# Joint expert tiles for two batches: 39 tiles in three lists in place of 23 and 23

## The diff under test

Rows of both batches go into one DRAM buffer with a region of 2048 rows for each expert, so that each expert has begun tiles only once: 39 tiles. The three routing parts (batch 0, half of batch 1, the other half) each make a list of the row at which each tile begins: 9 tiles full from the first part alone, 8 more that are full with the second, and the 22 that remain. TensorE reads these rows for its expert numbers, where it read packed words before; the DMA queue of SyncE reads them for its row loads. Counts are taken over all tokens so far, and the list steps of VectorE run on one partition, in several places of the routing and of the first four tiles. The batch's whole output is complete later: batch 0 after 31 tiles, with its combining behind the last tile. The write of zeros to the buffer becomes one of 17408 rows of 516 bytes, where it was 8,192 + 1,024 rows and 2,944 rows. In the diff below, the removed list functions of VectorE and their calls in the first tiles are left out; they stand in the kernel before. Eleven matmuls that kept TensorE busy after the last logits are gone.

```diff
-ST = K * N // P + E - 1
-SLOT_TILES = NB * ST
+def full_tiles(rows):
+    return -(-(rows - E * (P - 1)) // P)
+PARTS = [(0, NT), (NT, NT + GT), (NT + GT, TILES)]
+SLOT_TILES = NB * K * N // P + E - 1
+WAVES = [0, full_tiles(K * N), full_tiles(K * (N + GW)), SLOT_TILES]
+WAVE_TILES = [WAVES[k + 1] - WAVES[k] for k in range(3)]
+FIRST_DONE = WAVES[2] + K * N // P + E - 1 - WAVES[1]
 XR = D + 1
-CHUNKS = [[(0, 1), (1, 4), (4, 10), (10, ST)], [(0, 2), (2, 4), (4, 8), (8, 14), (14, ST)]]
-REGION = N
+CHUNKS = [[(0, 1), (1, 4), (4, 9)], [(9, 10), (10, 12), (12, 17)], [(17, 18), (18, 21), (21, 25), (25, 31), (31, SLOT_TILES)]]
+REGION = NB * N
+REGION_BITS = REGION.bit_length() - 1
+UNUSED = E * REGION // P
 REGION_ROWS = E * REGION + E * P
-ZERO_RUNS = 12
+ZERO_RUNS = 17
 ZERO_RUN = REGION_ROWS * XR // P // ZERO_RUNS
-PARTS = [(0, 0, NT), (1, 0, GT), (1, GT, NT)]
 LOGITS = [GB - 1, GB, GB + 1]
-HALF = 12
 WARM_UP = 17
-STAY_WARM = {("OT", 3): 10, ("X2", 2): 4, ("LG", 2): 12, ("R", 1): 5, ("X2", 3): 2, ("LG", 3): 11}
+STAY_WARM = {("OT", 3): 10, ("X2", 2): 4, ("LG", 2): 12, ("R", 1): 5, ("X2", 3): 2}
 Y_PLACES = 26
+PLACED = [0, SLOT_TILES - Y_PLACES, FIRST_DONE, SLOT_TILES]
...
-        rows_in = [a[:, 0:ST * XR].rearrange("p (t d) -> p t d", d=XR) for a in lo_of]
+        first_rows, last_rows = [a[:, 0:n * XR].rearrange("p (t d) -> p t d", d=XR)
+                                 for a, n in zip(lo_of, (WAVES[2], WAVE_TILES[2]))]
...
-        second = rows_of[0][:, 0, :, :]
+        second = xn[:, 0:NT, 0:D]
...
-            eng.wait_ge(y_placed[b][0], 16 * HALF)
-            eng.wait_ge(y_placed[b][1], 16 * (ST - HALF))
+            for k in range(NB + b):
+                eng.wait_ge(y_placed[k], 16 * (PLACED[k + 1] - PLACED[k]))
...
-                    sp.wait_ge(zero_ready, 1)
-                    sp.dma_start(xs_tiles, zero[:].unsqueeze(1).to_broadcast([P, ST, XR])).then_inc(xs_zeroed[0], 16)
                     sp.wait_ge(zeros_ready, 1)
                     sp.dma_start(xs_flat, zeros.unsqueeze(1).to_broadcast([P, ZERO_RUNS, ZERO_RUN])
-                                 ).then_inc(xs_zeroed[1], 16)
-            drained(sp, ("AV", 2))
-            sp.wait_ge(scattered[0], 16 * K * NT)
-            for k, (a, z) in enumerate(CHUNKS[0]):
-                sp.dma_start(rows_in[0][:, a:z, :], xs_tiles[:, a:z, :]).then_inc(rows_loaded[0][k], 16)
-            sp.wait_ge(table_ready, NB)
-            _, first = nc.values_load_multi_w_load_instructions(
-                first_row[0:1, 0:ST], engines=[mybir.EngineType.SP], min_val=0, max_val=REGION_ROWS - P,
-                skip_runtime_bounds_check_because="the table counts at most 23 tiles")
-            drained(sp, ("AV", 3))
-            sp.wait_ge(scattered[1], 16 * K * NT)
-            for k, (a, z) in enumerate(CHUNKS[1]):
-                for t in range(a, z):
-                    sp.dma_start(rows_in[1][:, t, :], xs[1][bass.ds(first[t], P), :]).then_inc(rows_loaded[1][k], 16)
+                                 ).then_inc(xs_zeroed, 16)
+            for wave in range(3):
+                sp.wait_ge(table_ready, wave + 1)
+                _, first = nc.values_load_multi_w_load_instructions(
+                    first_row[0:1, WAVES[wave]:WAVES[wave + 1]], engines=[mybir.EngineType.SP], min_val=0,
+                    max_val=REGION_ROWS - P,
+                    skip_runtime_bounds_check_because="the table names a tile of a region or an unused one")
+                drained(sp, ("AV", 3 if wave == 2 else 2))
+                sp.wait_ge(scattered[wave], 16 * K * (PARTS[wave][1] - PARTS[wave][0]))
+                for a, z in CHUNKS[wave]:
+                    for t in range(a, z):
+                        sp.dma_start(rows_in(t), xs[bass.ds(first[t - WAVES[wave]], P), :]).then_inc(rows_loaded[a], 16)
...
-            def scatter(b, tokens):
-                for part, (of, first, _) in enumerate(PARTS):
-                    if of == b and tokens.start == first:
-                        pool.wait_ge(slots_ready, part + 1)
-                        pool.wait_ge(xs_zeroed[b], 16)
-                for t in tokens:
-                    pool.wait_ge(again_ready, GB * b + t // GT + 1)
+            def scatter(part, tokens):
+                if tokens.start == PARTS[part][0]:
+                    pool.wait_ge(slots_ready, part + 1)
+                    pool.wait_ge(xs_zeroed, 16)
+                for i in tokens:
+                    b, t = divmod(i, NT)
+                    pool.wait_ge(again_ready, i // GT + 1)
                     for k in range(K):
-                        src = xn_again[b][:, t, :] if k == 1 else xn[:, b * NT + t, :]
+                        src = xn_again[b][:, t, :] if k == 1 else xn[:, i, :]
                         nc.gpsimd.indirect_dma_start(
-                            xs[b][:, :], bass.IndirectOffsetOnAxis(ap=slots[:, b, k, t:t + 1], axis=0),
-                            src, None).then_inc(scattered[b], 16)
-            def place_outputs(b):
-                pool.wait_ge(dest_ready, b + 1)
-                for t in range(ST):
-                    i = b * ST + t
-                    pool.wait_ge(y_ready, i + 1)
+                            xs[:, :], bass.IndirectOffsetOnAxis(ap=slots[:, b, k, t:t + 1], axis=0),
+                            src, None).then_inc(scattered[part], 16)
+            def place_outputs(wave):
+                pool.wait_ge(dest_ready, wave + 1)
+                for t in range(WAVES[wave], WAVES[wave + 1]):
+                    pool.wait_ge(y_ready, t + 1)
                     nc.gpsimd.indirect_dma_start(
-                        placed[b][:, :], bass.IndirectOffsetOnAxis(ap=dest[:, i:i + 1], axis=0),
-                        y[:, i % Y_PLACES, :], None).then_inc(y_placed[b][t // HALF], 16)
+                        placed[:, :], bass.IndirectOffsetOnAxis(ap=dest[:, t:t + 1], axis=0),
+                        y[:, t % Y_PLACES, :], None).then_inc(y_placed[sum(t >= z for z in PLACED[1:3])], 16)
...
-            scatter(1, range(0, GT))
-            scatter(1, range(GT, NT))
-            for b in range(NB):
-                place_outputs(b)
+            scatter(1, range(*PARTS[1]))
+            scatter(2, range(*PARTS[2]))
+            for wave in range(3):
+                place_outputs(wave)
...
+            def place(part):
+                first, end = PARTS[part]
+                b, a, n = first // NT, first % NT, end - first
+                wait_misc(dve, ("R", part))
                 dve.wait_ge(sg_ready, NB)
+                bank = misc(("R", part))
+                slot = bank[:, 0:n * E].rearrange("p (t e) -> p t e", e=E)
+                link(nc.vector.tensor_tensor(prod[:, :, 0:n, :], hot[:, :, a:a + n, :],
+                                             slot.unsqueeze(1).to_broadcast([P, K, n, E]), ALU.mult))
+                link(nc.vector.tensor_reduce(slotf[:, :, 0:n], prod[:, :, 0:n, :], AXX, ALU.add))
+                nc.vector.tensor_scalar(slots[:, b, :, a:a + n], slotf[:, :, 0:n], float(E * REGION - 1), None,
                                         ALU.min).then_inc(slots_ready, 1)
+                nc.vector.tensor_copy(counts[:, part, :], bank[0:1, n * E:n * E + E]).then_inc(bank_free(("R", part)), 1)
+                drained(dve, ("R", part))
+            region_tile = c[0:1, C_EIGHTH:C_EIGHTH + E]
+            def tiles_counted(out, part, first, op):
+                most_tiles = PARTS[part][1]
+                cmp = compare[:, 0:E * most_tiles].rearrange("p (e n) -> p e n", n=most_tiles)
+                full = c[0:1, C_J + first:C_J + first + most_tiles].unsqueeze(1).to_broadcast([1, E, most_tiles])
+                link(nc.vector.scalar_tensor_tensor(
+                    out=cmp, in0=full, scalar=float(P),
+                    in1=counts[:, part, :].unsqueeze(2).to_broadcast([1, E, most_tiles]), op0=ALU.mult, op1=op))
+                link(nc.vector.tensor_reduce(out, cmp, AXX, ALU.add))
+            def whole_tiles(out, part):
+                tiles_counted(out, part, 1, ALU.is_le)
+            def begun_tiles(out, part):
+                tiles_counted(out, part, 0, ALU.is_lt)
+            def ends_of(q):
+                cmp = compare[:, 0:E * E].rearrange("p (e f) -> p e f", f=E)
+                link(nc.vector.tensor_tensor(cmp, tiles_q[:, q:q + E].unsqueeze(1).to_broadcast([1, E, E]),
+                                             c[0:1, C_UP_TO:C_UP_TO + E * E].rearrange("p (e f) -> p e f", f=E), ALU.mult))
+                link(nc.vector.tensor_reduce(ends_q[:, q:q + E], cmp, AXX, ALU.add))
+            def pass_ends(n, q):
+                link(nc.vector.tensor_tensor(ends_passed[:, 0:n * q].rearrange("p (j q) -> p j q", q=q),
+                                             ends_q[:, 0:q].unsqueeze(1).to_broadcast([1, n, q]),
+                                             c[0:1, C_J:C_J + n].unsqueeze(2).to_broadcast([1, n, q]), ALU.is_le))
+            def steps_passed(n, q):
```

(211 more changed lines are left out.)

169 lines of the change are left out of this document (45 added, 124 removed).

## The computation

```python
x = x + attn(layernorm(x), W_spin, b_spin, W_global, W_J, beta)   # x: (2, 1024, 128)
# the mixture, over all 2048 tokens, E, K, D, H = 8, 2, 128, 256
scores = softmax(x @ gate_w.T)
top_scores, sel = top_k(scores, 2)
order = argsort(sel.T.reshape(-1), stable=True)
y = silu(x_sorted @ w1[e]) * (x_sorted @ w3[e]) @ w2[e]           # rows sorted by expert
out = zeros.at[tok_sorted].add(y * scores_sorted[:, None])
```

## Baseline

| | |
|---|---|
| time, median of 3 runs | 198.38 us (198.24 to 199.33) |
| time of the profiled execution | 198.1 us |
| span of the profile | 196.2 us |
| busy: TensorE / VectorE / ScalarE / GpSimd | 171.4 / 135.7 / 102.6 / 119.4 us |
| mean granted TensorE clock | 0.969 |
| share of the chain that ended last: TensorE / VectorE / DMA | 67% / 18% / 5% |

### Its profile

One profiled execution on the slowest core, in us unless ns is written; L12 is line 12 of the kernel. 1 busy time (PEld: TensorE's weight loads), 2 busy tenths in 40 slices (PEclk: granted clock), 3 DMA queues, 4 the chain that ended last, 5 costly groups with the idle time before them and its releaser, 6 DMA issues.

```text
span 196.2 us, 3802 instructions
## 1 busy us (share of the span) xinstructions
PE 171.4 (87%) x1111; PEld 137.4 (70%) x1111; DVE 135.7 (69%) x431; ACT 102.6 (52%) x256; POOL 119.4 (61%) x138
## 2 busy tenths in 40 slices
PE   7689899999997999998997899999899999998100
PEld 2247767999995689897544588888788888886100
DVE  1877989965548989969964657875455555679524
ACT  3152779455537862673331465656556565664322
POOL 2667384699652201777868777777777777556500
PEclk9999999999999999999999999999999999999755
DMA  6999999201000000111118711115751451113263
GB/s 199 394 295 193 341 380 319 66 3 53 0 0 0 5 0 3 40 56 40 40 45 188 215 54 56 42 55 138 184 154 57 130 182 52 40 45 107 94 201 120
DMA packets 18689, 22.49 MB, mean 115 GB/s; under 512 B 2192, under 2 KB 14224, under 8 KB 18544
## 3 DMA queue, kind: packets, MB, share of 16 engines
q1 hardware_dynamic: 14800, 15.61, 27.6%
q0 software_dynamic: 2496, 5.13, 8.1%
q10 hardware_dynamic: 1376, 1.53, 2.6%
HBM read 9.81 MB, written 12.45 MB: 114 GB/s over the span
## 4 chain that ended last, share of the span: by engine, by line
PE 67%; DVE 18%; DMA 5%; issue 3%; ACT 2%; POOL 2%; ACTq 0%; DVEq 0%; POOLq 0%
PE S L1260 11%; PE S L1245 6%; PE S L1247 5%; PE S L1246 5%; PE PT L1252 5%; PE PT L1105 4%; PE PT L1185 4%; DVE pT_lo L679 4%; PE MI L1039 4%; PE MI L1041 3%; PE MI L1040 3%; DVE x_normed L647 3%; DVE neg_max L672 3%; PE PT L1230 3%; PE MI L1047 2%
## 5 line engine op out<-in xcount | busy, mean ns | idle before, releaser
L435 POOL DMA_INDIRECT placed<-probs_and_stage,output_rows x46 | 44.1, 960 | 17.3 <-DVE probs_and_stage L952 9.9
L942 DVE TENSOR_TENSOR x_normed_T<-x_normed_T,S 128x256 f32<-128x256 f32 x46 | 19.4, 421 | 23.0 <-ACT x_normed_T L576 22.7
L1260 PE MATMUL S<-w_rows,probs_and_stage 128*128 x184 | 29.4, 283 | 1.8 <-ACT probs_and_stage L584 1.1
L1260 PEld LDWEIGHTS S<-w_rows,probs_and_stage 128*128 128x128 f32 x184 | 24.0, 190 | 6.0 <-issue 3.1
L425 POOL DMA_INDIRECT xs<-x_normed,slots x16 | 16.1, 1005 | 16.5 <-DVE slots L790 11.3
L679 DVE TENSOR_TENSOR pT_lo<-PT,pT_hi 128x512 fp32r<-128x512 f32 x32 | 20.5, 684 | 8.0 <-ACT pT_hi L507 7.9
L576 ACT ACTIVATE x_normed_T<-S 128x256 f32<-128x256 f32 x46 | 17.6, 383 | 15.1 <-PE S L1247 15.1
L507 ACT CAST pT_hi<-PT 128x512 fp32r<-128x512 f32 x32 | 17.2, 591 | 14.3 <-PE PT L1105 14.3
L584 ACT COPY probs_and_stage<-PT 128x256 f32<-128x256 f32 x46 | 17.1, 372 | 13.9 <-PE PT L1252 13.7
L1245 PE MATMUL S<-w_hi,e_hi 128*128 x46 | 22.1, 479 | 0.0
L500 ACT ACTIVATE probs_and_stage<-S,neg_max 128x1024 f32<-128x1024 f32 x16 | 18.1, 1129 | 4.9 <-DVE neg_max L672 4.9
(11 more groups left out here) (147 smaller groups left out, 382.6 us busy)
## 6 DMA issues: line engine op xcount, KB each, us to landing
xs<-tanh_arg_and_rows SPq DMA_DIRECT2D x1, 4644.0 KB, 29.0
probs_and_stage<-w SPq DMA_DIRECT2D x8, 256.0 KB, 5.9
pT_lo<-xs SPq DMA_DIRECT2D x24, 64.5 KB, 2.6
xs<-zero SPq DMA_DIRECT2D x1, 1483.5 KB, 16.9
w_rows<-w SPq DMA_DIRECT2D x1, 1024.0 KB, 8.4
s_tokens<-placed SPq DMA_DIRECT2D x4, 256.0 KB, 3.9
out<-x_tokens SPq DMA_DIRECT2D x8, 128.0 KB
sT_hi<-placed ACTq DMA_DIRECT2D x4, 256.0 KB, 3.8
```

What stands on the lines that cost most here:

```text
L435: nc.gpsimd.indirect_dma_start(placed[b][:, :], bass.IndirectOffsetOnAxis(ap=dest[:, i:i + 1], axis=0), y[:, i % Y_PLACES, :], None).then_ ...
L1260: ins = pe.matmul(S[:, 1, u * GW:u * GW + D], hT[:, u, k * P:(k + 1) * P], w2s[:, bass.ds(e, 1), k, :].rearrange("p a n -> p (a n)"), star ...
```

## On the chip

The kernel now needs 1.3% more time.

The changed kernel takes 200.89 us (median of 4 runs, 199.43 to 202.16) where the kernel before takes 198.31 us beside it. The ratio is 1.0133, with a 95% interval of 1.0085 to 1.018: slower by 1.3%, where 5% less was forecast. The profiled execution took 201.57 us, its span is 198.9 us (196.2 before), and the mean granted TensorE clock is 0.932 (0.969 before).

The account below looks back on a forecast made before the run. TensorE, tile after tile, was taken as the bound: 198.4 - 10.3 (seven tiles) + 0.7 (list steps) + 1.0 (reads) - 1.0 (warm matmuls) = 188.8, less some 0.5 for freer evacuations: 188.3 us, range 185.3 to 192.0.

Parts of the forecast that it names:

- The saving of seven tiles: Expert matmul loop on TensorE: 39 tiles instead of 46, seven fewer at 1.473 us each, 10.3 us off the path.
- The cost of the reads: TensorE's list reads: 8 and then 22 numbers instead of 3 packed words with a 0.67 us gap; 1 us more allowed.
- The start: Routing and first four tiles: 0.7 us added for VectorE's list steps, 1 us given back for eleven dropped warm matmuls.
- GpSimd and the end: Last placing start on GpSimd at 171.6 us against TensorE's 173.4 us, so little taken back; end behind it unchanged.
- The adds for batch 0: Behind the last tile: they move into VectorE's idle time while batch 1's rows land, and cost nothing.
- the 0.5 us expected there: End of the loop: last two evacuations left free by the moved batch 0 adds, some 0.5 us saved.
- A rival that came near by luck: Rows of tiles 9 and 17 late: two 4 us stalls, 3 us more VectorE steps, 199.5 us; slower given 0.03.
- the zeros written before: Zero write to the buffer: 9.0 MB instead of 6.1 MB, ending long before the first scatter at 77.9 us.

## Afterwards

### Why the prediction was wrong

**The main cause.** The changed kernel is slower because TensorE reads its two later lists of first rows, 8 and 22 words, by loads that begin at words 9 and 17 of their table. These loads take 2.04 and 5.21 us, about 0.24 us a word, and TensorE issues no matmul behind them until they are done. It stands still for 1.84 and 5.00 us, and the granted clock falls after each. With one word read of each of the two lists the kernel took 191.06 us, 9.8 us less than the changed kernel's 200.89 us. With all words read, but from words 0, 32 and 64, it took 193.1 us; that is 7.8 us less, with no work left out.

**The saving of seven tiles: right.** The prediction took 7 tiles at 1.473 us, 10.3 us, off TensorE's path. (It divided 67.76 us by 46 tiles. The stretch begins with the second tile's gate matmul, since the first tile's ran at 109.81 us, and so holds 45: 1.51 us a tile and 10.5 us for seven.) With one word read of each later list, the stretch from the first to the last `down` fell from 68.47 us before to 57.54 us, that is 10.9 us. It was given back whole: in the changed kernel the stretch is 68.43 us.

**The cost of the reads: this is the step that failed.** The prediction saw that reading 3 words left TensorE a gap of 0.67 us, and allowed 1 us more for reading 8 and 22 words. Measured, the two gaps sum to 6.84 us, 6.2 us more than before in place of 1 us. The size was wrong even by the prediction's own row: 0.67 / 3 is 0.22 us a word, and 30 words would be 6.7 us. For long reads that straight line holds only where the read begins at a place like word 9 or 17. In the trace of the kernel before, SyncE read 23 words from word 0 in 2.07 us. With 23 words in place of 3 read by TensorE in the kernel before, the read took 2.19 us from word 0 (200.8 us in all) and 5.70 us from word 9 (204.67 us in all).

The page "Runtime: NRT & Kernel Launch" of the Trainium skill, section "Instruction fetch mechanics", gives about 200 ns for each register that such a load fills, for loads from HBM that the runtime puts in. The loads here are the kernel's own and read SBUF. The reads from words 9 and 17 lie near that figure, with 0.24 us a word; the read of 8 words from word 32 took 0.61 us, 0.08 us a word, and does not.

**The clock: not in the sum at all.** Behind the 5.00 us gap the granted clock was 0.59 and 0.72 in the two stretches from 140 to 150 us, that is, part of the time at 1.2 GHz in place of 2.4. The next three tiles took 7.47 us from `down` to `down` where three take 4.4 us: 3.0 us lost. Behind the first gap, two tiles took 4.80 us in place of 2.95 us: 1.9 us lost. Gaps of 6.84 us and 4.9 us of slow tiles make 11.7 us, against 10.9 us of loop time that went away when the reads were cut to one word. That kernel's loop still loses about 1.3 us elsewhere: its first two `down` lie 2.16 us apart at the low clock, and two later distances are 1.76 and 1.77 us, at the one-word read and behind VectorE's list steps. The sum fits to half a microsecond. The page "TensorE: Matmul & The Clock Gate" of the Trainium skill, section "Part 1: The HAM clock gate", says that an idle TensorE drops to 1.2 GHz and that activity brings it back. These stretches agree: the granted clock was 1.00 before the 5.00 us gap and through most of it, 0.50 from 141 to 147 us, and 1.00 again from 148 us, with TensorE busy from 141.82 us on.

**The start: wrong sign.** The prediction added 0.7 us for list steps and gave back 1.0 us for eleven dropped warm matmuls. The first `down` came 2.9 us later instead (116.39 us for 113.51 us). The first tile's gate matmul starts only 0.3 us later. What follows is slow twice over: the granted clock is 0.64 from 110 to 115 us (1.00 before), and VectorE works off the last part's slots and the third list's steps between the first tiles. The clock fell at about 107 us. Ahead of that, TensorE had stood idle for 1.61 us until VectorE's normalised rows came, behind six list steps; before the change this wait was 0.69 us, and the clock stayed full. The lateness of the first `down` stays when the reads are cheap: 116.76 us with one word read of each later list, 116.87 us with the lists at words 0, 32 and 64. Putting the eleven matmuls back made the kernel 3.0 us slower, 203.94 us. So dropping them was right, though not for the reason given: they ran at the low clock, and the first tile waited behind them. With the lists at words 0, 32 and 64, moving the six list steps behind the last normalisation changed nothing (193.53 us for 193.1 us); VectorE then came to the last logits later, and TensorE waited 2.77 us there. How the 2.9 us divide between the clock and VectorE's steps was not measured and stays open.

**GpSimd and the end: right to leave out, for different reasons.** The prediction had GpSimd nearly as late as TensorE at the end of the loop. It was never behind: it waited 20.6 us for results, and still 6.1 us when TensorE read one word of each later list. The adds for batch 0 were said to cost nothing. In the changed kernel they are on the chain, from 187.63 to 192.92 us, while the first gathered rows of batch 1 were there from 191.4 us on. The end still lasts 14.1 us, as before (14.2 us), so the 0.5 us expected there did not come.

**A rival that came near by luck.** The prediction gave a time of 199.5 us for the case that the rows of tiles 9 and 17 come late, with two stalls of 4 us and 3 us of list steps (188.3 + 8 + 3 is 199.3). The measured 200.89 us lies near it, and there were two stalls ahead of those tiles. But rows were not what TensorE waited for: the stalls went when its reads were cut, with every row load left as it was. One more number of the prediction is off without weight in the sum: the zeros written before were 6.3 MB, not 6.1 MB.

**What the parts add up to.** Between the two profiled spans: start +2.9 us, loop -0.04 us, end -0.1 us, together +2.7 us, which is 198.9 less 196.2. The loop is -10.9 us of tiles and +10.9 us of reads with what the clock adds.

### What to carry to other kernels

While TensorE reads words into registers, it issues no matmul (5.00 us of standstill for a read of 5.21 us). Ask the trace for the duration of that load itself, and scale it by the words before calling it small. Lay a table out so that each read of it begins at a round place (words 0, 32 and 64 here), or pack the words. A gap in TensorE's stream costs more than its length where the granted clock falls behind it, so price each gap of some microseconds with the slow tiles that follow.

### What the runs showed of the hardware

How long a register load takes depends on where it begins, which no row had made one expect. On TensorE, from the `TENSOR_LOAD` records of the kernels before and after and of their variants:

| words | begins at word | us | us a word |
|---|---|---|---|
| 1 | 9; 17 | 0.32; 0.30 | 0.32; 0.30 |
| 3 | 0; 3 (packed table) | 0.96; 0.86 | 0.30 |
| 8 | 9 | 2.04 | 0.25 |
| 8 | 32 | 0.61 | 0.08 |
| 9 | 0 | 1.04 | 0.12 |
| 22 | 17 | 5.21 | 0.24 |
| 22 | 64 | 1.87 | 0.09 |
| 23 | 0 | 2.19 | 0.10 |
| 23 | 9 | 5.70 | 0.25 |

That the start matters is shown by three pairs with equal counts, 8, 22 and 23 words. From word 9 the time grows in a straight line, 0.32, 2.04 and 5.70 us for 1, 8 and 23 words: 0.25 us for each further word. From words 0, 32 and 64 it grows more slowly. A guess that fits roughly is that from such a start each whole group of 8 words costs little and each word left over about 0.24 us: 22 words from word 64 leave 6, 1.4 us of the 1.87 us. The groups would have to be counted from the first word read, since the read from word 9 also holds words 16 to 23 and 24 to 31 and gained nothing by them. No run tests this guess, and none tells whether the word's number in the table counts or its address in SBUF. SyncE's reads show the like: 4.73 us for 22 words from word 17 and 1.67 us from word 64; 5.15 us for 23 words from word 9 and 2.05 us from word 0.

The second surprise is that matmuls meant to keep the clock up can run at the low clock themselves. Put back behind the last logits, the eleven found the granted clock falling to 0.50. They covered 4.22 us where they had covered 2.53 us, and the kernel lost 3.0 us.
